# A graph network on one core: more looked-up tiles in the first and the last layer, three banks of edge weights

### What does this kernel compute?

```python
edge_index = jnp.stack([src, dst])
h = jnp.maximum(_layernorm(x, axis=-1), 0.0)
x = x + _L0_gnn_ref(h, edge_index, ...)      # first: reads h[src], h[dst]; an MLP of both; scatter to both ends
h = jnp.maximum(_layernorm(x, axis=-1), 0.0)
x = x + _L1_gnn_ref(h, src, dst, edge_weight)
h = jnp.maximum(_layernorm(x, axis=-1), 0.0)
x = x + _L2_gnn_ref(h, edge_index, ...)
h = jnp.maximum(_layernorm(x, axis=-1), 0.0)
x = x + _L3_gnn_ref(h, edge_attr_16, ..., edge_index)

def _L3_gnn_ref(node_attr, edge_attr, W1, b1, W2, b2, root, edge_index):   # last
    h = jax.nn.relu(edge_attr @ W1 + b1)                  # 16 -> 128
    weights = (h @ W2 + b2).reshape(-1, IN_CH, OUT_CH)    # a 16 x 16 matrix for each edge
    messages = jnp.einsum('ei,eio->eo', node_attr[edge_index[0]], weights)
    out = jax.ops.segment_sum(messages, edge_index[1], num_segments=n_nodes)
    return out + node_attr @ root
```

### Which lines change?

PT[0] goes from 3 to 4 and PT[3] from 4 to 6. The masked rows of the first layer go into two pieces of another tile, and its folded rows into the bank `p_e`, which the hidden sums of the first layer no longer use; these alternate between two banks. In the last layer the product of the lookup is 768 columns wide and made in two stretches (256 and 512 columns) over parts of both banks of `p_ends`, which leaves three banks to the edge weights. The wait for the looked-up rows stands at j = 2 instead of j = 4, since the looked-up tiles now begin there.

```diff
--- before.py
+++ after.py
@@ -42,8 +42,8 @@
 
 STEPS = TILES // DC
 assert STEPS % DU == 1
-PT = {0: 3, 1: 6, 2: 12, 3: 4}
-UNITS = {n: [(o, min(4, PT[n] - o)) for o in range(0, PT[n], 4)] for n in PT}
+PT = {0: 4, 1: 6, 2: 12, 3: 6}
+UNITS = {n: [(o, min(4, PT[n] - o)) for o in range(0, PT[n], 4)] for n in PT} | {3: [(0, PT[3])]}
 UN = {n: len(UNITS[n]) for n in PT}
 RING = {0: 1, 1: 4, 2: 3, 3: 1}
 CR = C + 1
@@ -51,7 +51,8 @@
 
 FIRST3 = [t for t in range(CT - PT[3]) if t % HALF < HALF // 2]
 SECOND3 = [t for t in range(CT - PT[3]) if t % HALF >= HALF // 2]
-assert all(t % HALF >= HALF // 2 for t in range(CT - PT[3], CT))
+
+LOOKED3 = min(t % HALF for t in range(CT - PT[3], CT))
 DT = TILES // 8
 SG = 2
 G_ACT = 2
@@ -250,9 +251,10 @@
         p_c, p_d = (p_pair[1][:, k * 512:(k + 1) * 512] for k in range(2))
         p_e = ps("p_e")
         p_hid = [p_a, p_b]
-        p_hid0 = [p_a, p_b, p_e, p_a]
+        p_hid0 = [p_a, p_b, p_a, p_b]
         p_ab = [p_c, p_d]
-        p_w = [p_c, p_d, p_e, p_acc]
+        p_w = [p_c, p_d, p_e]
+        p_picked3 = p_ends[0:NP, 1024 - PT[3] * EP:1024]
 
 
         s_in = sem("s_in")
@@ -381,9 +383,12 @@
         lob = {0: unused[0:HR, :, L0:L0 + 2 * PT[0] * EP].rearrange("p s (q e) -> p s q e", q=2),
                1: [part_of(t, at, (2, PT[1] * EP)) for t, at in ((packed16, 0), (dig_p.bitcast(F16), 2 * 2 * BT * R0))]} | {
             n: part_of(dig_g.bitcast(F16), 0, (2, 2, PT[n] * EP)) for n in (2, 3)}
-        masked0 = part_b[:, :, :, :].rearrange("p q c t -> p (q c t)").bitcast(F32)[0:HR, 0:PT[0] * EP]
+
+        half_f = stat_m.shape[2] * stat_m.shape[3] * CT // 2
+        masked0 = (dig_p.bitcast(F32).rearrange("p (s w) -> p s w", s=2)
+                   [0:HR, :, half_f - PT[0] // 2 * EP:half_f])
         p_picked0 = p_pick[0:HR, 0:PT[0] * EP]
-        p_folded0 = p_pick[0:EP, PT[0] * EP:PT[0] * (EP + CR)]
+        p_folded0 = p_e[0:EP, 0:PT[0] * CR]
         masked3 = (prod[:, :, :, :].rearrange("p t a c -> p (t a c)")[0:NP, 0:2 * PT[3] * EP]
                    .rearrange("p (r e) -> p r e", r=2))
         p_folded3 = p_xt[0:EP, 2 * EP:2 * EP + PT[3] * 2 * C]
@@ -1593,7 +1598,8 @@
                     dve.wait_ge(s_picked[0], chunk + 3)
 
                     dve.wait_ge(s_folded[0], chunk + 2)
-                    v.scalar_tensor_tensor(masked0, lob[0][:, s, 1, :], high_r[:, 0:1], p_picked0,
+                    high, product = (t.rearrange("p (k w) -> p k w", k=2) for t in (lob[0][:, s, 1, :], p_picked0))
+                    v.scalar_tensor_tensor(masked0, high, high_r[:, 0:1], product,
                                            ALU.is_equal, ALU.mult).then_inc(s_masked[0], 1)
 
                 c.link(v.tensor_copy(rank[:, :], rank_i[:, :]))
@@ -1886,7 +1892,7 @@
                 c.link(v.memset(tail[:, :], 0.0))
                 dve.sem_inc(s_gfree[3], 2)
                 dve.sem_inc(s_gfree_b, 2)
-                dve.sem_inc(s_mfree[3], 4)
+                dve.sem_inc(s_mfree[3], 3)
                 dve.sem_inc(s_picked[3], 2)
                 dve.sem_inc(s_masked[3], 1)
                 dve.sem_inc(s_folded[3], 2)
@@ -1900,7 +1906,7 @@
 
                     dve.wait_ge(s_folded[3], chunk + 1)
                     v.scalar_tensor_tensor(masked3[:, s, :], lob[3][:, s, 1, :], row_high[:, 0:1],
-                                           p_pick[0:NP, 0:PT[3] * EP], ALU.is_equal, ALU.mult).then_inc(s_masked[3], 1)
+                                           p_picked3, ALU.is_equal, ALU.mult).then_inc(s_masked[3], 1)
 
                 def chunk3(c, i, s, chunk, i_next, more=True):
 
@@ -1916,7 +1922,7 @@
 
                             c.wait(back=2)
                         c.mark(v.tensor_tensor(weighted[j % 3],
-                                               p_w[j % 4][0:EP, :].rearrange("p (u o i) -> p u o i", u=2, o=C),
+                                               p_w[j % 3][0:EP, :].rearrange("p (u o i) -> p u o i", u=2, o=C),
                                                rows[:, j].unsqueeze(2).to_broadcast((EP, 2, C, C)), ALU.mult))
 
                     def add_up(j):
@@ -1941,6 +1947,7 @@
                     for j in range(1, HALF):
                         if j == HALF // 2:
                             dve.wait_ge(s_gat_b[s], (i + 1) * (len(SECOND3) * 16))
+                        if j == LOOKED3:
                             dve.wait_ge(s_put_in[3], chunk + 2)
                         multiply(j)
 
@@ -2090,7 +2097,7 @@
                 for j in range(4):
                     if j == 2:
 
-                        pe.wait_ge(s_hs[0], i2 * 4 + 1)
+                        pe.wait_ge(s_hs[0], i2 * 4 + 2)
                     rows = slice(2 * C * j, 2 * C * (j + 1))
                     te.matmul(p_hid0[j][:, 0:4 * EP], w1_0[rows, j, :], xt[rows, :, :].rearrange("p q e -> p (q e)"),
                               start=True, stop=True, tile_position=(2 * C * j, 0)).then_inc(s_hp[0], 1)
@@ -2125,7 +2132,7 @@
 
                 pe.wait_ge(s_masked[0], chunk + 2)
                 for k in range(PT[0]):
-                    last = te.matmul(p_folded0[:, k * CR:(k + 1) * CR], masked0[:, k * EP:(k + 1) * EP],
+                    last = te.matmul(p_folded0[:, k * CR:(k + 1) * CR], masked0[:, k // 2, k % 2 * EP:(k % 2 + 1) * EP],
                                      fold_r[:, :], start=True, stop=True)
                 last.then_inc(s_folded[0], 1)
 
@@ -2388,7 +2395,8 @@
             def weights3(i2, j, banks):
 
                 pe.wait_ge(s_hs[3], i2 * 4 + j // 2 + 1)
-                pe.wait_ge(s_mfree[3], i2 * HALF + j + 1)
+
+                pe.wait_ge(s_mfree[3], i2 * HALF + (max(j + 1, min(j, 1) + 2) if banks == 3 else j + 1))
                 for u in range(2):
                     at = ((j % 2) * 2 + u) * EP
                     last = te.matmul(p_w[j % banks][0:EP, u * OO:(u + 1) * OO], hid[:, j // 2, at:at + EP],
@@ -2437,9 +2445,11 @@
 
                 pe.wait_ge(s_masked[3], chunk + 1)
                 pe.wait_ge(s_put_in[3], chunk + 1)
-                for k in range(2 * B):
-                    last = te.matmul(p_pick[0:NP, 0:PT[3] * EP], tabs[:, k % B, k // B, :], oht[3][:, s, k % B, :],
-                                     start=k == 0, stop=k == 2 * B - 1)
+
+                for at in (slice(0, (PT[3] - 4) * EP), slice((PT[3] - 4) * EP, PT[3] * EP)):
+                    for k in range(2 * B):
+                        last = te.matmul(p_picked3[:, at], tabs[:, k % B, k // B, :], oht[3][:, s, k % B, at],
+                                         start=k == 0, stop=k == 2 * B - 1)
                 last.then_inc(s_picked[3], 1)
 
             def fold3(s, chunk):
@@ -2465,18 +2475,18 @@
                 def chunk3(chunk, i_next, s_next):
 
                     for j in range(2):
-                        weights3(chunk, j, 4)
+                        weights3(chunk, j, 3)
 
                     pe.wait_ge(s_put_in[3], chunk + 2)
                     turn_attributes(i_next, s_next)
                     for j in range(2, 4):
-                        weights3(chunk, j, 4)
+                        weights3(chunk, j, 3)
                     pe.wait_ge(s_xts[3], chunk + 2)
                     pe.wait_ge(s_hs[3], chunk * 4 + 4)
                     hidden_sums(0, 1)
                     pick3(s_next, chunk + 1)
                     for j in range(4, HALF):
-                        weights3(chunk, j, 4)
+                        weights3(chunk, j, 3)
                     pe.wait_ge(s_hs[3], chunk * 4 + 6)
                     hidden_sums(2, 3)
                     fold3(s_next, chunk + 1)
@@ -2493,7 +2503,7 @@
                     chunk3(2 * i + 1, i + 1, 0)
                 chunk3(CHUNKS - 2, PAIRS - 1, 1)
                 for j in range(HALF):
-                    weights3(CHUNKS - 1, j, 4)
+                    weights3(CHUNKS - 1, j, 3)
                 carry(2)
 
             pe.wait_ge(s_w2t, 1)
```

### What did one profiled run look like?

The page is one execution under the profiler, slowest core; times in us unless marked ns, Lnnn a source line. Parts: engine busy times, 40 slices in busy tenths (PEclk is TensorE's granted clock), DMA queues, the critical chain, the costliest instruction groups (busy, mean ns, idle before and its releaser), DMA issues.

```text
span 3277.9 us, 55158 instructions
## 1 busy us (share of the span) xinstructions
PE 2646.0 (81%) x15888; PEld 2126.3 (65%) x15888; DVE 2666.1 (81%) x5685; ACT 1332.2 (41%) x2362; POOL 2234.6 (68%) x2311
## 2 busy tenths in 40 slices
PE   5608999899999814999999997888829897989882
PEld 4606877787778703998898985555516565656661
DVE  8855999898989918999988996888827888888883
ACT  0004665565556502676666664555402121212210
POOL 0176777777777367878787883656537777777774
PEclk8656999999989956999999998999959999999996
DMA  3031111111111113211111111444312122111211
GB/s 121 9 110 19 19 19 19 33 19 35 18 34 19 36 22 112 31 31 28 30 31 27 31 27 47 120 120 122 100 35 40 29 57 53 37 51 39 52 32 25
DMA packets 153388, 150.38 MB, mean 46 GB/s; under 512 B 62415, under 2 KB 135349, under 8 KB 150124
## 3 DMA queue, kind: packets, MB, share of 16 engines
q1 hardware_dynamic: 86380, 126.25, 12.9%
q0 software_dynamic: 66944, 23.48, 7.2%
HBM read 119.56 MB, written 30.02 MB: 46 GB/s over the span
## 4 chain that ended last, share of the span: by engine, by line
POOL 25%; PE 24%; DVE 21%; issue 18%; DMA 7%; ACT 1%; DVEq 1%; POOLq 0%; ACTq 0%; SPq 0%
POOL gat L686 21%; PE p_ends L2027 8%; DMA gat<-table,istage 6%; PE p_pair L2229 5%; PE p_pair L2107 3%; DVE prod L1570 3%; DVE stat_m L1194 2%; POOL last_rows L745 2%; DVE wide L1629 2%; DVE wide L1640 2%; POOL starts L735 2%; PE p_ends L2229 2%; DVE onehot L1103 1%; PE p_ends L2120 1%; DVE stat_m L1556 1%
## 5 line engine op out<-in xcount | busy, mean ns | idle before, releaser
L686 POOL DMA_INDIRECT gat<-table,istage x1750 | 1830.6, 1046 | 553.2 <-issue 459.8
L2027 PE MATMUL p_ends<-onehot,stat_m 128*112 128x448 bf16 x4000 | 948.5, 390 | 21.6 <-DVE onehot L1176 10.2
L2027 PEld LDWEIGHTS p_ends<-onehot,stat_m 128*112 128x112 bf16 (+1 forms) x4000 | 874.0, 305 | 76.2 <-issue 53.4
L1176 DVE TENSOR_SCALAR onehot<-iota_lo,lstage 128x448 bf16<-128x448 f16 x1000 | 332.8, 346 | 63.7 <-PE p_ends L2027 63.7
L880 ACT ACTIVATE hid<-p_pair,b1c 128x512 f32<-128x512 f32 x200 | 126.5, 684 | 501.4 <-PE p_pair L2372 501.4
L686 POOL DMA_INDIRECT gat<-table2f,istage x200 | 206.3, 1032 | 133.6 <-ACT wide L1008 79.5
L816 ACT ACTIVATE ea<-iota_lo,lstage 128x448 f16<-128x448 f16 x200 | 122.1, 658 | 293.2 <-PE p_ends L2027 228.7
L2107 PEld LDWEIGHTS p_pair<-w,hid 128*128 128x128 f32 x1600 | 205.8, 202 | 42.1 <-issue 41.0
L2229 PE MATMUL p_pair<-stat_m,tabs 112*112 112x512 f16 x800 | 196.3, 389 | 25.7 <-ACT stat_m L1002 21.6
L2394 PE MATMUL p_pair<-w2t,hid 128*128 128x256 f32 x800 | 208.2, 406 | 8.7 <-DVEq L1924 8.5
L2107 PE MATMUL p_pair<-w,hid 128*128 128x32 f32 x1600 | 212.3, 284 | 0.0
(11 more groups left out here) (346 smaller groups left out, 5299.5 us busy)
## 6 DMA issues: line engine op xcount, KB each, us to landing
onehot<-digits_t SPq DMA_DIRECT2D x100, 336.0 KB, 4.0
gat<-table,istage POOLq DMA_INDIRECT x1750, 2.4
running<-wide SPq DMA_DIRECT2D x15, 1280.0 KB, 4.6
stat_m<-starts SPq DMA_DIRECT2D x10, 1600.0 KB, 6.4
onehot<-digits_t SPq DMA_DIRECT2D x50, 224.0 KB, 4.2
stat_m<-digits_t SPq DMA_DIRECT2D x50, 178.5 KB
packed<-digits_t SPq DMA_DIRECT2D x25, 336.0 KB
stat_m<-digits_t SPq DMA_DIRECT2D x25, 336.0 KB, 4.3
```

The costliest lines, as they stand in the source:

```text
L686: pool.indirect_dma_start(row(s, t, d), None, table, bass.IndirectOffsetOnAxis(istage[:, s, d, t:t + 1], 0)).then_inc(landed[s], 16)
L1176: row = v.tensor_scalar(onehot_row(4, g, 0, k), iota_lo[0:EP, :], lstage[:, s, 0, t:t + 1], None, ALU.is_equal)
L2027: last = te.matmul(acc, masks[:, s, q, :, g * og + k], onehot_row(ring, g, d, k), start=False, stop=False, skip_group_check=True)
```

### How fast was the old version?

| what | value |
|---|---|
| median of 3 runs | 3281.74 us (3281.4 to 3287.59) |
| profiled execution: time, span | 3279.69 us, 3277.9 us |
| granted TensorE clock, mean | 0.888 |
| busy PE / VectorE (DVE) | 2646.0 (81%) / 2666.1 (81%) us |
| busy GpSimd (POOL) / ScalarE (ACT) | 2234.6 (68%) / 1332.2 (41%) us |
| all gathers of L686 into `gat` from 1750 issues | 1830.6 us busy, 553.2 us idle before them |

### Did it help?

Run time went up by 3.8%.

The changed kernel took 3410.25 us (median of 4 runs, 3391.73 to 3416.11) against 3283.06 us before: a ratio of 1.0375 over all runs (95% interval 1.0334 to 1.0417; the two medians alone give 1.0387), or 127 us more. The forecast was 3248 us, and its range ended at 3292 us. The profiled execution took 3416.11 us, 6 us above the median.

A forecast was written before the change was run, and what follows sets the result against it. GpSimd's gathers were taken to bound both changed layers, then TensorE and VectorE. From 3281.7 us, 24 us saved in the first layer and 10 us in the last gave 3248 us, range 3215 to 3292 us.

The forecast's parts named there:

- Gathers set the pace in both layers, and the change takes them off the path: First and last layers: GpSimd's gathers set periods of 17.5 and 15.0 us a chunk; without them TensorE and VectorE set the pace.
- The first layer goes from 17.5 to 17.0 us a chunk, 24 us saved: First layer: one gather fewer, a fourth tile adding about 0.8 us on TensorE; 0.5 us less over 50 chunks.
- the pace that ten gathers would allow in the last layer: Last layer: with two gathers fewer a chunk, GpSimd alone would allow 12.7 us a chunk.
- Three banks take back most of what the gathers free, 14.8 us a chunk in the last layer, 10 us saved: Last layer: fourth weights wait for the first multiply, VectorE runs dry before the fifth; 0.2 us less over 50 chunks.
- less what denser packing gives: Last layer: a reduction, given no size, of the 15.2 us of TensorE work a chunk with two more tiles.
- The period of 15.0 us in the forecast: Last layer before the change: time per chunk, of which 12 gathers make 14.9 us.
- The strongest way to the other side: Last layer 15.6 us a chunk, 30 us more; first layer gains only 10 us: 3302 us. Slower by over 0.2%: chance 0.18.

### Why was the prediction wrong?

**The main cause.** In the last layer the fourth edge weights must wait for a PSUM bank that the first multiply frees, and the hidden sums and a lookup grown from 1.93 to 2.81 us stand behind that wait. VectorE runs dry in every chunk, and the short idle of TensorE is followed again and again by a half-rate clock. The layer's edge-weight matmuls span 899.5 us instead of 751.2. It takes both halves of the change: three banks alone made the kernel 36.2 us slower (3320.13 against 3283.9 us), six looked-up tiles with four banks made it 36.0 us faster (3247.92 us), the first layer's part alone made it 18.0 us faster (3265.93 us), and all together made it 127 us slower (3410.25 against 3283.06 us). Added up, the three parts would have given about 3266 us; the other 144 us exist only where three banks and six looked-up tiles meet.

**Why the two do not add up.** Before the change an ordinary chunk took about 15.1 us because the gathers took so long; in the three chunks behind a scan, where gathers had run ahead, it took only 12.6 to 13.8 us. Three banks alone made all the ordinary chunks 14.2 to 14.9 us, which still fits into 15.1, so most of the cost stayed hidden. Six tiles with four banks made them 13.5 or 13.6 us. Both together make them 15.6 or 16.1 us at full clock: now nothing hides the bank's cost.

**How these 144 us divide.** With the wait of the fourth edge weights filled with matmuls that nobody reads, the changed kernel took 3348.55 us, 62 us less: that much was the clock between the scans. The other 83 us (3348.55 against 3265.93 us) stay. Most of them are there at full clock, in the waits for the bank; about 15 us (an estimate: four chunks with a scan, in each of which VectorE waits 6.27 instead of 2.46 us) are still the half-rate clock, after TensorE has idled 9.07 us through a scan.

**"Gathers set the pace in both layers, and the change takes them off the path": right.** GpSimd's share of the chain that ended last fell from 25% to 6%, and in the last layer it now waits for VectorE. In the first layer it is only just off: from 500 to 700 us its 143 gathers still fill 152.9 + 44.9 us, 3.7 us of them in wait for a buffer, which is 16.6 us a chunk.

**"The first layer goes from 17.5 to 17.0 us a chunk, 24 us saved": right in kind, a little large.** Its MLP matmuls spanned 852.8 us before and 835.3 us after, 17.5 us less or 0.35 us a chunk, and that part alone saved 18.0 us. By the starts of the maskings the mean chunk went from 17.3 to 16.9 us. TensorE is busy 100.00 of 100 us from 500 to 600 us, and the chain that ended last runs through it alone there, so it is the new limit, as forecast. (Two small slips: 0.5 us over 50 chunks is 25 us, and the pace that ten gathers would allow in the last layer, given as 12.7 us, comes to 12.4 or 12.5 us at 1.24 us each. Nothing hung on them.)

**"Three banks take back most of what the gathers free, 14.8 us a chunk in the last layer, 10 us saved": this step failed.** The order of events was right: the fourth edge weights wait for the first multiply, the lookup starts later, VectorE runs dry before the fifth. Its size was not worked out but guessed so as to leave a gain of 0.2 us. Measured at full clock a chunk takes 15.6 or 16.1 us, not 14.8, and the layer lost 148 us (899.5 - 751.2) where 10 us were to be saved. The order on TensorE and the durations of its groups give this: from the first multiply's end TensorE needs edge weights, hidden sums, lookup and edge weights again before VectorE gets its fifth input, and VectorE has only six operations of about 0.6 us start to start to bridge them; it waits 2.46 us. With four banks and the same six looked-up tiles the chunk takes 13.5 or 13.6 us, so the bank costs over 2 us of each chunk, and no term of the sum held that. The same 13.5 us show an error the other way: the forecast added up 15.2 us of TensorE work a chunk from busy times, 1.7 us more than the whole chunk took with all that work in it. It had called this "less what denser packing gives" and put no number to it.

**A term that was missing: the scans.** Five times in the last layer VectorE scans a block of ten chunks for 7.2 us, four times between chunks and once at the layer's end. Before, the gathers ran on meanwhile, and short chunks made the time good. The chunk with a scan, and the next, by the starts of the masking in the kernel before:

```profile
2607.82 0.74 DVE L1902 SCALAR_TENSOR_TENSOR prod<-onehot,row_high,p_ends 112x512 f32<-112x512 f16 x1
2614.06 7.22 DVE L1640 TENSOR_TENSOR_SCAN wide<-same,tail,wide  x16 [0.45 <-DVE wide L1935]
...
2630.69 0.74 DVE L1902 SCALAR_TENSOR_TENSOR prod<-onehot,row_high,p_ends 112x512 f32<-112x512 f16 x1
2643.34 0.73 DVE L1902 SCALAR_TENSOR_TENSOR prod<-onehot,row_high,p_ends 112x512 f32<-112x512 f16 x1
```

22.9 us, then 12.7 us; ten chunks from scan to scan take 151.4 us (2630.69 to 2782.05), 15.1 us each, as if there were no scan. The period of 15.0 us in the forecast hid it. Once compute sets the pace nothing makes the scan good: with the wait filled, ten chunks take 170.9 us, of which 28.2 us are the chunk with the scan. So of the 19.5 us that this kernel loses per block, about 13 are lost in the chunk with the scan (28.2 - 15.1) and 6.5 in the nine others, measured against an average chunk of 15.1 us. (Chunk for chunk it is 28.2 against 22.5 us and 142.7 against 128.9 us, since the kernel before made its scan good in the short chunks.) Not all of the 13 is the scan: 3.8 us are the longer wait for the fifth edge weights, as the lookup behind the 9.07 us of idle took 4.75 instead of 2.81 us. With four banks the scan is just as exposed, yet its chunk took 24.2 us and ten chunks 146.0 us, 5.4 us less than before (151.4), although the ordinary chunk fell by 1.5 us. The exposed scan thus takes back much of the gain; the step from 146.0 to 170.9 us is the bank, 21 us in the nine ordinary chunks and 4 in the one with the scan.

**A second missing term: the clock.** The forecast took TensorE's durations at their mean and did not ask what its waits would do to them. In the changed kernel chunks of 15.6 us stand among others of 17.3 and 19.4 us, in which the same matmuls take up to 1.8 times as long, and the mean clock from 2600 to 2700 us, a stretch with one scan in both kernels, fell from 0.93 to 0.84. The Trainium skill, in TensorE: Matmul & The Clock Gate, section "A second HAM failure mode: psum-queue depth-cycling", describes a kernel whose short idles between groups of matmuls, as it cycles through PSUM banks, make the clock swing between its two levels. This case agrees in the main: idles of 1.4 to 1.9 us at the bank wait go with the falls, filling them brought the clock to 1.00 away from the scans, and this was worth 62 us. But the length of one idle does not settle it. The kernel before has some as long, without a fall behind this one and with one behind another:

```profile
2698.11 1.13 PE L2394 MATMUL p_ends<-w2t,hid 128*128 128x256 f32 x4 [1.62 <-DVEq L1924]
...
2850.04 1.13 PE L2394 MATMUL p_ends<-w2t,hid 128*128 128x256 f32 x4 [1.69 <-DVEq L1924]
...
2854.13 3.76 PE L2394 MATMUL p_pair<-w2t,hid 128*128 128x256 f32 x8
```

The last group takes 1.97 us elsewhere. What decides which idle is followed by a fall stays open.

**The strongest way to the other side** was named with the right mechanism: three banks and a longer lookup, 15.6 us a chunk. That is just what the shorter of the chunks took at full clock. Its price, 3302 us, left out the exposed scans and the clock, and the range ended at 3292 us, below even that.

### What carries over to other kernels?

When a resource is halved or cut (a bank, a buffer), write down what is queued behind the new wait on the engine that works in program order; here waits of 1.1 to 1.8 us with a lookup of 1.93 us behind them kept the ordinary chunk under the pace of the gathers, and waits of 1.4 to 1.9 us with a lookup of 2.81 us did not. A period measured while one engine sets the pace hides the pauses of the others: before moving the limit, list the scans and stages that the old limit absorbed. Test two parts of a change separately and together, since here a gain of 36 us and a loss of 36 us made a loss of 144 us beside the first layer's gain. Whether the lookup could stand ahead of the fourth edge weights was not tested.

### What did the runs show of the hardware?

- Short waits can cost more than their length. TensorE idled 1.4 or 1.9 us in chunks of 15.6 or 16.1 us, and its granted clock kept falling to half: the lookup took 4.37 us instead of 2.81, the chunk 19.4 us instead of 15.6. Five chunks in a row had the same idles and no fall, though (2689 to 2768 us). Four banks, without the wait, had the clock at 1.00 from 2800 to 2900 us, a stretch with no scan in it.
- After a long pause TensorE came back at half rate: after 9.16 us of idle through a scan the lookup of the kernel before took 3.66 us instead of 1.93; after 9.07 us in the kernel with the filled wait it took 4.75 us instead of 2.81.
- Useless matmuls in a wait were a net gain: ten of them in each chunk, 1.25 us together, made the changed kernel 62 us faster.
- How often the clock fell was not the same in every chunk or execution. The four runs of the changed kernel spread over 24 us, those of the kernel with six tiles and four banks over 3 us. The fastest of the four, 3391.73 us, had the highest mean clock, 0.885 against 0.879 or 0.880; that the falls make the whole spread was not tested.
- A lookup of 768 columns in two stretches of 256 and 512 took 2.81 us for 16 matmuls, against 1.93 us for 8 of 512 columns: about in proportion to its columns. The Trainium skill, in PSUM — Partial Sum Buffer, section "The four PSUM rules", states that one matmul's output stays within one bank, which is why the product has two stretches; no run here tried it otherwise.
